# Where TensorE's four transposes and two half products stand among its six layer-1 matmuls

### Which function is being tuned?

```python
E = emb_tables[:, X, :]                       # gathered rows, f32
A = jnp.transpose(E, (1, 0, 2, 3))
P = A * jnp.swapaxes(A, 1, 2)                 # pairwise products, upper triangle summed
fm2 = jnp.einsum('bijd,ij->b', P, mask)[:, None]
dnn = A.reshape(A.shape[0], DNN_IN)
dnn = dnn + relu(X_dense @ dense_W.T + dense_b)
h = relu(_bn(dnn @ W1.T + b1, g1, beta1))     # layer 1, 10816 -> 256
h = relu(_bn(h @ W2.T + b2, g2, beta2))
return sigmoid(fm1 + fm2 + h @ Wout.T + bout)
```

### What was edited?

The step's first four layer-1 matmuls are put ahead of the alternation, and the last two take the places around the fourth transpose. In the last six steps, which have three layer-1 matmuls each, one goes ahead and two take those places. The number and the operands of all instructions stay. The first eight steps have their own order and are untouched.

```diff
             def step(j):
 
                 u, v = j + D_AHEAD, j + T_AHEAD
+                last = 6 if j < NU - LATE else 3
+                layer1(j, 0, last - 2)
                 if v < NU:
                     transpose(v, 0)
                 if u < NU:
...
                     dense_product(u, 1)
                 if v < NU:
                     transpose(v, 2)
-                layer1(j, 0, 1)
+                layer1(j, last - 2, last - 1)
                 if v < NU:
                     transpose(v, 3)
-                layer1(j, 1, 6 if j < NU - LATE else 3)
+                layer1(j, last - 1, last)
```

### What does the profiler show before the change?

One profiled execution on the slowest core, in us unless ns is written; L12 is line 12 of the kernel. 1 busy time (PEld: TensorE's weight loads), 2 busy tenths in 40 slices (PEclk: granted clock), 3 DMA queues, 4 the chain that ended last, 5 costly groups with the idle time before them and its releaser, 6 DMA issues.

```text
span 370.4 us, 6825 instructions
## 1 busy us (share of the span) xinstructions
PE 358.5 (97%) x2172; PEld 281.7 (76%) x2172; DVE 227.3 (61%) x868; ACT 271.4 (73%) x539; POOL 214.5 (58%) x243
## 2 busy tenths in 40 slices
PE   6989799999999999999999999999999999999896
PEld 4767577777777777777777777777777777777675
DVE  4335545545555555655557766677766777777774
ACT  5588997888888778776787676776766766666635
POOL 6777777777777736757466667367765566000000
PEclk9999999999999999999999999999999999999999
DMA  5788787766777746666556576366667479200000
GB/s 153 191 243 252 230 296 219 211 190 190 217 200 204 220 119 169 184 185 190 166 162 180 157 216 205 104 188 185 183 161 215 117 164 169 55 2 2 0 2 0
DMA packets 22449, 60.17 MB, mean 162 GB/s; under 512 B 4962, under 2 KB 5346, under 8 KB 22416
## 3 DMA queue, kind: packets, MB, share of 16 engines
q0 software_dynamic: 13312, 44.42, 44.1%
q1 hardware_dynamic: 8960, 15.33, 14.0%
q10 hardware_dynamic: 144, 0.01, 0.0%
HBM read 58.95 MB, written 0.79 MB: 161 GB/s over the span
## 4 chain that ended last, share of the span: by engine, by line
PE 89%; ACT 5%; DVE 3%; issue 2%; DMA 1%; SPq 0%; ACTq 0%
PE acc L738 64%; PE xps L696 11%; PE xps L719 10%; ACT xhi L445 1%; PE xps L806 1%; PE xps L672 1%; ACT kept L383 1%; DVE xlo L582 1%; DMA kept<-small 1%; ACT xps L434 1%; PE acc L752 1%; ACT kept L385 1%; ACT dense L420 1%; PE acc L831 1%; DVE product L566 0%
## 5 line engine op out<-in xcount | busy, mean ns | idle before, releaser
L356 POOL DMA_INDIRECT gath<-table,idx x208 | 206.4, 992 | 68.9 <-issue 58.4
L582 DVE TENSOR_TENSOR xlo<-xps,xhi 128x512 fp32r<-128x512 f32 x167 | 115.3, 691 | 127.8 <-ACT xhi L445 127.3
L434 ACT ACTIVATE xps<-xps 128x512 f32<-128x512 f32 x170 | 99.4, 585 | 77.2 <-PE xps L696 76.6
L738 PE MATMUL acc<-xhi,whi 128*128 128x512 f32 x334 | 141.0, 422 | 2.1 <-DVE xlo L582 2.1
L738 PE MATMUL acc<-xlo,whi 128*128 128x512 f32 x334 | 139.8, 419 | 0.0
L738 PE MATMUL acc<-xhi,wlo 128*128 128x512 f32 x334 | 131.9, 395 | 0.0
L719 PE MATMUL xps<-identr,gathr 128*128 128x128 f32 x624 | 124.1, 262 | 0.6 <-ACT xps L434 0.6
L445 ACT CAST xhi<-xps 128x512 fp32r<-128x512 f32 x167 | 99.0, 593 | 5.8 <-PE xps L719 5.8
L719 PEld LDWEIGHTS xps<-identr,gathr 128*128 128x128 f32 x624 | 86.9, 141 | 8.6 <-issue 1.3
L696 PE MATMUL xps<-xd,dense 126*128 126x256 bf16 x340 | 79.3, 286 | 1.8 <-DVE xlo L582 1.8
L738 PEld LDWEIGHTS acc<-xlo,whi 128*128 128x128 f32 x334 | 62.7, 188 | 19.1
(11 more groups left out here) (77 smaller groups left out, 130.8 us busy)
## 6 DMA issues: line engine op xcount, KB each, us to landing
wraw<-w1t SPq DMA_DIRECT2D x43, 256.0 KB, 3.7
gath<-table,idx POOLq DMA_INDIRECT x208, 3.8
dense<-parts SPq DMA_DIRECT2D x27, 84.0 KB
parts<-dense SPq DMA_DIRECT2D x3, 255.7 KB, 4.0
dense<-d SPq DMA_DIRECT2D x1, 511.4 KB, 5.9
kept<-small SPq DMA_DIRECT2D x1, 140.0 KB, 2.7
w<-w2t SPq DMA_DIRECT2D x1, 128.0 KB, 6.8
kept<-xs SPq DMA_DIRECT2D x1, 104.0 KB, 2.1
```

The lines of the kernel that those rows point to most:

```text
L356: nc.gpsimd.indirect_dma_start(gath[:, f % NA, t, :], None, table, bass.IndirectOffsetOnAxis(ap=idx[:, f, t:t + 1], axis=0)).then_inc(gath ...
L434: nc.scalar.activation(xps[u % NPS][:], xps[u % NPS][:], ACT.Relu).then_inc(relu_done, 1)
L582: nc.vector.tensor_tensor(x_at(xlo, late_lo, u), xps[u % NPS][:], x_at(xhi, late_hi, u).bitcast(f32), ALU.subtract).then_inc(lo_done, 1)
L738: ins = nc.tensor.matmul(acc[t][g][:], weights, moving, start=(kt == 0 and term == 0), stop=(kt == NKT - 1 and term == 2))
```

### What were the times without the change?

| what | before |
|---|---|
| time, median of 3 runs | 371.26 us (370.42 to 371.9) |
| profiled execution, its own time | 372.17 us |
| span of the profiled execution | 370.4 us |
| granted TensorE clock, mean | 0.998 |
| TensorE matmul busy | 358.5 us (97%) |
| ScalarE busy | 271.4 us (73%) |
| VectorE busy | 227.3 us (61%) |
| GpSimd busy | 214.5 us (58%) |

### What did the forecast say?

TensorE was taken to bound the steady stretch, its matmuls busy 97% of the span. 371.26 + 2.5 (1.5 for meetings, 1 for a hold) = 373.8 us, with 373.4 taken as likeliest; range 369.5 to 377.5.

### What happened to the run time?

Slower: a run takes 1.2% more time than it did.

| what | before | after |
|---|---|---|
| time, median of 6 runs each | 371.49 us (370.42 to 372.02) | 375.86 us (374.78 to 377.22) |
| ratio after / before | | 1.0118, 95% interval 1.0091 to 1.0144 |
| profiled execution, its own time | 372.17 us | 376.21 us |
| span of the profiled execution | 370.4 us | 374.4 us |
| granted TensorE clock, mean | 0.998 | 0.998 |

The kernel became 4.4 us slower (0.0118 x 371.5; 3.4 to 5.4 by the interval), and its span 4.0 us longer. The list of TensorE's waits after the change, with the columns of the earlier trace rows, is

What follows compares the result with a forecast made beforehand.

Steps and rivals of the forecast that it cites:

- nothing for faster or slower issue: Steady step on TensorE: every instruction keeps its neighbours around the cycle, so nothing was counted for faster issue.
- The way to the other side: Wait for xlo behind a long matmul hides 0.03 us of issue in 162 steps; near 366.5 us; chance of faster 0.14.
- The slack lost: Ordinary step: xlo needed 1.36 us earlier, about 1.0 us of slack really lost; the remaining slack suffices there.
- six such meetings, 6 x 0.25 = 1.5 us: Steps where ScalarE makes whi and all three kept copies: xlo 0.25 us behind the need, six times, 1.5 us.
- Some stalls will be absorbed: Whole kernel: the reason for taking 373.4 us as likeliest instead of the sum of 373.8.
- I add 1 us for one such hold: From 30 to 60 us, ScalarE busy: a wait for xlo also holds back transposes and half products; 1 us added.
- the last steps I count as even: End of the kernel: the last steps were taken to add or save nothing.

### Why was the prediction right in its direction and too small in its size?

It forecast 373.4 us, 2.1 over the kernel before and with a range of 369.5 to 377.5, by waits for `xlo`. Measured were 375.86 us, 4.4 us more (ratio 1.0118, 1.0091 to 1.0144), and 4.0 us more of span.

**The main cause.** With four layer-1 matmuls ahead of the transposes, the first user of a unit's `xlo` stands about 1.0 us sooner in relation to the transposes that feed it. Where ScalarE does its weight copy and its kept copies in one burst, `xlo` misses it, and TensorE waits: in one such place of the changed kernel `xlo` ended at 70.32 us and the matmul that was due at 69.89 started at 70.38. That is about 2.9 us of the 3.9 us by which the last `xlo` came later. The other 0.95 us is the place of the transposes, four matmuls further back in TensorE's order, which the end of the kernel passes on in full. With two matmuls ahead instead of four the kernel was 1.5 us slower than before instead of 4.4; with one kept copy of ScalarE put off by a step, the new order took 372.47 us and the old 370.72, 1.75 us apart instead of 4.4.

**Right: nothing for faster or slower issue.** The prediction said that around the cycle every instruction keeps its neighbours. Over the units (half tiles) from 79 to the last, 169, more than half of the kernel, `xlo` fell back by another 0.09 us only. The way to the other side, that the semaphore wait would be hidden behind a long matmul and save 0.03 us in each step, did not show.

**Right: who is late and why.** The slack lost was put at 1.0 us and the lateness at ScalarE's bursts. Before such an `xlo` VectorE sat idle for 2.26 us until `xhi` came, and with one of ScalarE's kept copies put off by a step the waits behind 60 us went nearly all (2.1 us of `xlo` shift in four jumps became 0.1), without a change to VectorE's queue.

**Wrong in size: "six such meetings, 6 x 0.25 = 1.5 us".** Six is the right number of bursts in which ScalarE makes the weight copy and all three copies of gathered rows, but 0.25 us is not their price. The meeting that was read (the `xlo` at 107.82 us in the kernel before) cost 0.46 us, and three earlier ones 0.54 to 0.59 us each; with the two later ones, 0.21 and 0.12 us, the six give 2.5 us; smaller losses before and behind them add 0.5. Two terms were left out. The prediction measured the lateness to the end of `xlo`, but the matmul starts 0.06 us behind that, and the weight load behind a wait is no longer hidden: in the meeting looked at closely the matmul after the delayed one came 0.33 us later instead of 0.23, another 0.10 us. And one meeting was taken for all, although ScalarE's third kept copy shrinks from field to field: 0.69 us in the first of the six bursts, 0.53 in the one that was read, 0.26 in the last. A sample from the middle understates the early ones. "Some stalls will be absorbed" was wrong as well; the shift never went back by more than 0.06 us.

**Right in amount by luck, wrong in kind: "I add 1 us for one such hold" from 30 to 60 us.** `xlo` did jump by 1.10 us at unit 15 (47 us). But a hold is work that TensorE does later, not more of it. Only 0.15 us of that jump is TensorE's loss; 0.95 us is the new place of the transposes, which holds for the rest of the kernel. The transposes came 0.93 us later from unit 10 on, but up to unit 14 their `xhi` waited for ScalarE's own backlog and did not show it (in the kernel before, ScalarE has no idle time from 41.96 to 45.73 us). With the new order from step 66 on, far from that stretch, 0.90 us appeared within two units.

**Wrong: "the last steps I count as even".** This is where the 0.95 us is paid. TensorE's work can be resorted against its transposes for nothing only if the end waits for TensorE. Here it waits for a chain on VectorE, which runs without idle time over the last units and begins when the transposes of unit 165 have become its `xhi`. When the old order was put back for the steps from 150 on, 0.95 us came back and the kernel took 374.93 us instead of 375.86; with the new order in steps 66 to 149 alone it took 372.35, and with it from 66 to the end 373.32.

### What carries over to other kernels?

In a software pipeline an order that is neutral around the cycle still moves two things: the slack between a producer and its first user, and the phase of the producer's input against the rest. Price the first in the worst bursts of the producing engine, at several places of the kernel, and the second at the end: ask which engine's chain the end hangs on, and whether its first link has moved. Two traces of one program are best compared unit by unit, since jumps then show where the loss arose, and a plateau shows where nothing is lost.

### What did the runs show of the hardware?

The weight load of a matmul that waits on a semaphore was not done ahead; the wait stands ahead of both in the program. In the steady stretch of the changed kernel a load starts together with the matmul before it (70.72 with the matmul at 70.71), but the load behind the wait for `xlo` started at 70.37, with its own matmul at 70.38, and the next matmul followed after 0.33 us instead of 0.23. With two matmuls ahead of the transposes instead of four even an `xlo` that came just in time for the matmul (0.24 us behind its predecessor) delayed the weight load by 0.26 us and put the next matmul 0.32 us behind. So a wait cost 0.09 us where the matmul itself was in time.

The Trainium skill, "TensorE: Matmul & The Clock Gate", section "Architectural detail: the array is 16× 32×32, not 1× 128×128", says that TensorE's queue can pull weight loads ahead of matmuls in flight. The steady stretch agrees with it, with a load 0.22 us ahead of its matmul (70.72 and 70.94); behind the wait for `xlo` the load came no earlier than its matmul.
